# Causal mask for the row maxima: added by TensorE, one maximum pass for all heads of a bank

## The diff under test

`row_max` no longer adds the mask. TensorE writes the scores of a bank without closing the accumulation, then adds the triangle (0, or -1e30 above the diagonal) to the diagonal block of every head of the bank by one matmul more: a bf16 identity times the bf16 triangle, repeated over the heads. VectorE then takes the maxima of all heads of the bank with one `tensor_reduce`. The triangle and the identity are made in bf16 by two VectorE copies ahead of the loop. The second pass over the scores (`causal`) keeps its mask on VectorE.

```diff
--- before.py
+++ after.py
@@ -97,7 +97,9 @@
         ob = sb("ob", [P, C], F32)
         emb_sb = sb("emb_sb", [P, T], F32)
         mask_sb = sb("mask_sb", [P, T + P], F32)
-        mask_q_sb, mask_k_sb = mask_sb[:, 0:T], mask_sb[:, T:]
+        mask_q_sb, mask_k_sb = mask_sb[:, P:T], mask_sb[:, T:]
+        tri = sb("tri", [P, P], BF16)
+        idb = sb("idb", [P, P], BF16)
         warm = sb("warm", [P, 512], F16)
         table_out = sb("table_out", [P, 2], F16)
         idf = sb("idf", [P, P], F32)
@@ -172,7 +174,7 @@
         x_low = [sem(f"x_low{tt}") for tt in range(SUB)]
         proj_ready, qk_high, v_ready, v_kept = (
             sem("proj_ready"), sem("qk_high"), sem("v_ready"), sem("v_kept"))
-        bias_added = sem("bias_added")
+        bias_added, tri_ready = sem("bias_added"), sem("tri_ready")
         rope_done = [sem(f"rope_done{b}") for b in range(NB)]
         qk_low = [sem(f"qk_low{b}") for b in range(NB)]
         bits_ready, val_ready, w_high, w_low_first, w_low = (
@@ -654,15 +656,9 @@
                 b, g, f = fill(m)
                 dve.wait_ge(scores_ready, m // 2 + 1)
                 s = score_bank(m)
-                for n in range(HEADS if f == 0 else 2):
-                    if f == 0:
-                        h, qt, w = HEADS * g + n, 0, P
-                    else:
-                        h, qt, w = HEADS * g + 2 * (f - 1) + n, 1, T
-                    last = nc.vector.tensor_tensor_reduce(
-                        s[:, n * w:(n + 1) * w], s[:, n * w:(n + 1) * w], mask_q_sb[:, T - w:T], 1.0, -3e38,
-                        ALU.add, ALU.max, mx[:, b, qt, h:h + 1])
-                last.then_inc(max_taken, 1)
+                h, qt, heads = (HEADS * g, 0, HEADS) if f == 0 else (HEADS * g + 2 * (f - 1), 1, 2)
+                nc.vector.tensor_reduce(mx[:, b, qt, h:h + heads], s[:, :].rearrange("p (h k) -> p h k", h=heads),
+                                        mybir.AxisListType.X, ALU.max).then_inc(max_taken, 1)
 
             def shift(b):
 
@@ -743,6 +739,9 @@
             dve.wait_ge(const_in, 2 * 16)
             keep_v(0)
             keep_v(1)
+            dve.wait_ge(idh_in, 16)
+            nc.vector.tensor_copy(tri[:, :], mask_q_sb).then_inc(tri_ready, 1)
+            nc.vector.tensor_copy(idb[:, :], idh[:, :]).then_inc(tri_ready, 1)
             for n in range(NTILES):
                 if n in (SHIFT0, SHIFT1):
                     shift(n // SHIFT1)
@@ -862,8 +861,16 @@
                 for n in range(2 if f else HEADS):
                     for m in (2 * u, 2 * u + 1):
                         rows, i = head_rows(HEADS * fill(m)[1] + (2 * (f - 1) + n if f else n), KSCORE)
-                        last = mm(score_bank(m)[:, n * w:(n + 1) * w], qs[rows, b, i, T - P if f else 0:T if f else P],
-                                  ks[rows, b, i, 0:w], start=True, stop=True)
+                        mm(score_bank(m)[:, n * w:(n + 1) * w], qs[rows, b, i, T - P if f else 0:T if f else P],
+                           ks[rows, b, i, 0:w], start=n == 0, stop=False, skip_group_check=True)
+                heads = 2 if f else HEADS
+                if u == 0:
+                    pe.wait_ge(tri_ready, 2)
+                for m in (2 * u, 2 * u + 1):
+
+                    diagonal = score_bank(m)[:, :].rearrange("p (h k) -> p h k", h=heads)[:, :, w - P:w]
+                    last = mm(diagonal, idb[:, :], tri[:, :].unsqueeze(1).broadcast_to([P, heads, P]), start=False,
+                              stop=True, skip_group_check=True)
                 last.then_inc(scores_ready, 1)
 
             def transpose_shift(b):
```

## The computation

```python
# 16 heads of D = 16, T = 256 tokens
scores = jnp.einsum('bhqd,bhkd->bhqk', q, k) / np.sqrt(D)
causal = jnp.tril(jnp.ones((t, t), dtype=bool))
scores = jnp.where(causal, scores, -jnp.inf)
attn = jax.nn.softmax(scores, axis=-1)
out = jnp.einsum('bhqk,bhkd->bqhd', attn, v)
# beside it, on the same x: a feed-forward block with 4-bit weights
# (codes and scales are unpacked on chip), 256 -> 2048 -> 256
gate = xt @ Wg.T; up = xt @ Wu.T
out_ffn = (gelu(gate) * up) @ Wd.T
```

## Baseline

| | before |
|---|---|
| median of 3 runs | 129.99 us (129.39 to 130.1) |
| profiled execution, own time | 129.43 us |
| its span, slowest core | 127.7 us |
| span of the 8 cores | 125.5 to 127.7 us |
| mean granted TensorE clock | 0.932 to 0.946 |
| TensorE matmuls busy | 107.9 us, 85% |
| VectorE busy | 99.7 us, 78% |
| GpSimd busy | 67.1 us, 53% |
| ScalarE busy | 51.1 us, 40% |

### One profiled run, no edit

One profiled execution on the slowest core, in us unless ns is written; L12 is line 12 of the kernel. 1 busy time (PEld: TensorE's weight loads), 2 busy tenths in 40 slices (PEclk: granted clock), 3 DMA queues, 4 the chain that ended last, 5 costly groups with the idle time before them and its releaser, 6 DMA issues.

```text
span 127.7 us, 2324 instructions; the slowest of 8 cores (125.5 to 127.7 us)
## 1 busy us (share of the span) xinstructions
PE 107.9 (85%) x826; PEld 60.8 (48%) x826; DVE 99.7 (78%) x272; ACT 51.1 (40%) x91; POOL 67.1 (53%) x49
## 2 busy tenths in 40 slices
PE   6907999089994799998768947999999999999991
PEld 2305997034441234433223412335665556788980
DVE  4555981999999999999999999999989972302232
ACT  4048075212523124333313431239956965341120
POOL 7619505745979577865806969809942600222200
PEclk9985599958999779999999995899999999999999
DMA  2696658445599868991001585000000000000013
GB/s 94 138 286 209 186 112 219 169 158 144 86 178 296 140 130 155 238 227 44 3 0 17 119 207 159 6 0 3 4 5 0 3 5 0 0 0 5 0 53 111
DMA packets 10708, 12.47 MB, mean 98 GB/s; under 512 B 1384, under 2 KB 6440, under 8 KB 10696
## 3 DMA queue, kind: packets, MB, share of 16 engines
q1 hardware_dynamic: 10696, 12.33, 39.0%
HBM read 10.32 MB, written 1.97 MB: 96 GB/s over the span
## 4 chain that ended last, share of the span: by engine, by line
PE 40%; DVE 33%; issue 11%; DMA 11%; POOL 1%; ACT 1%; SPq 1%; DVEq 0%; POOLq 0%; ACTq 0%
PE bank L794 17%; PE bank L967 14%; DVE bits L603 7%; DVE W L618 6%; DVE bank L662 5%; DMA scale<-ws_scales 4%; DMA ws_scales<-sc 4%; DVE inter L683 3%; DVE bank L691 2%; DMA xs<-in_x 2%; DVE qk_space L640 2%; PE bank L865 2%; DVE mx L662 2%; PE bank L896 2%; PE bank L916 2%
## 5 line engine op out<-in xcount | busy, mean ns | idle before, releaser
L794 PE MATMUL bank<-xT,W 128*128 128x512 f16 x192 | 48.5, 409 | 3.7 <-issue 3.7
L372 POOL TENSOR_TENSOR W<-val,scale 128x1024 f16<-128x1024 f16 x11 | 23.9, 2171 | 26.5 <-DVE val L613 26.5
L794 PEld LDWEIGHTS bank<-xT,W 128*128 128x128 f16 x192 | 18.9, 104 | 29.3 <-issue 12.1
L967 PE MATMUL bank<-W 128*128 128x256 f16 x192 | 24.7, 273 | 0.0
L394 POOL TENSOR_TENSOR W<-inter,W 128x512 f16<-128x512 f32 x16 | 21.0, 1336 | 0.0
L662 DVE CUSTOM_DVE_ANT_0 bank<-bank,mask_sb 128x128 f32<-128x128 f32 (+1 forms) x64 | 20.6, 386 | 0.0
L471 ACT ACTIVATE gel<-bank 128x512 f32<-128x512 f32 x16 | 9.6, 597 | 26.3 <-PE bank L794 26.3
L967 PEld LDWEIGHTS bank<-W 128*128 128x128 f16 x192 | 17.5, 98 | 4.2 <-issue 1.9
L618 DVE TENSOR_TENSOR W<-val,scale 128x1024 f16<-128x1024 f16 x12 | 16.7, 1392 | 3.3 <-DMA scale<-ws_scales 3.2
L476 ACT ACTIVATE W<-inter 128x512 f16<-128x512 f32 x16 | 10.0, 626 | 15.0 <-DVE inter L683 15.0
L488 ACT ACTIVATE qk_space<-bank 128x512 f32<-128x512 f32 x24 | 13.2, 595 | 3.9 <-DVE bank L691 3.8
(11 more groups left out here) (69 smaller groups left out, 110.1 us busy)
## 6 DMA issues: line engine op xcount, KB each, us to landing
code<-in_codes SPq DMA_DIRECT2D x12, 256.0 KB, 6.8
scale<-ws_scales SPq DMA_DIRECT2D x12, 256.0 KB, 6.3
stack<-qk_space SPq DMA_DIRECT2D x4, 256.0 KB, 5.7
ks<-stack SPq DMA_DIRECT2D x12, 64.0 KB, 2.8
qs<-stack SPq DMA_DIRECT2D x12, 64.0 KB, 2.6
xs<-in_x SPq DMA_DIRECT2D x2, 256.0 KB, 3.8
w_space<-in_qkv_wT SPq DMA_DIRECT2D x1, 512.0 KB, 7.1
out<-res SPq DMA_DIRECT2D x4, 128.0 KB, 1.7
```

The source lines that it names most:

```text
L372: nc.gpsimd.tensor_tensor(W[:, :, 1, slice_cols(s)], val[:, s % 2, :, :].bitcast(F16), scale[:, s % SCALE_SLOTS, 1, :].unsqueeze(1).broadc ...
L794: last = mm(dst, lhs(a, pl), rhs(a, pr), start=start and n == 0, stop=stop and n == len(terms) - 1, skip_group_check=True)
L967: last = mm(out_sums(s4, tail), inter16(n, pl)[:, s4 // 2, (s4 % 2) * P:(s4 % 2 + 1) * P], W[:, par, pr, cols], start=n == 0 and s4 % 2 == ...
```

## A guess before measuring

VectorE mostly sets the gate/up loop's pace, TensorE close behind. 5.9 us less for maxima, about 0.4 us for copies, net 5.5, minus 1.8 us for mask matmuls: 3.7 us less, 126.3 us, range 124.3 to 129.2.

## Measured

New time over old: 0.9653, so faster.

| | before | after |
|---|---|---|
| median | 129.79 us (129.39 to 130.1, 4 runs) | 125.08 us (124.32 to 125.62, 4 runs) |
| ratio, 95% interval | | 0.9653 (0.9608 to 0.9699) |
| profiled execution: own time, slowest core's span | 129.43, 127.7 us | 125.62, 123.8 us |
| mean granted TensorE clock of the cores | 0.932 to 0.946 | 0.944 to 0.972 |
| VectorE busy, instructions | 99.7 us, 272 | 93.8 us, 170 |

The account below looks back on a forecast made before the run.

Parts of the forecast that it names:

- That VectorE, not TensorE, bounds the loop: Gate/up loop, about 36 to 87 us: VectorE has no idle time and mostly sets the pace, TensorE close behind.
- VectorE's saving: Row maxima in the gate/up loop: four-head banks from 1.00 to 0.60 us, two-head from 0.77 to 0.60, 5.9 us less.
- The copies: Two small VectorE copies ahead of the loop, where VectorE is also full: about 0.4 us added, net saving 5.5 us.
- The 1.8 us charged for TensorE's mask matmuls: 24 mask matmuls, some 3.6 us: most fit into TensorE's 7.6 us of waiting; 1.8 us shows, mainly at 42 to 55 us.
- The feared case: Reduction of a PSUM bank costs about 0.9 us instead of 0.60: 131.5 us; slower had chance 0.08.

## Review

### Why the prediction was right, and which terms were off

**Main cause.** VectorE's chain of instructions sets the pace of the gate/up loop, and the change takes 5.3 us of 19.7 us of row maxima from it, for 0.84 us of copies. From the first V to the first mask of the second pass, VectorE's stretch went from 58.48 to 54.46 us (mean of eight cores), 4.0 us, and everything behind it moved along: the median fell from 129.79 to 125.08 us, ratio 0.9653 (0.9608 to 0.9699). With VectorE's masked maxima put back and TensorE's mask matmuls kept, the kernel took 130.32 us beside 129.75 of the kernel before, the whole gain gone.

**That VectorE, not TensorE, bounds the loop: right.** TensorE's two slow stretches looked like part of the path: in the chain of waits of the kernel before, TensorE's matmuls stand from 42 to 55 us. VectorE had no idle time beside them, though, on seven of eight cores (0.8 us on core 3). With filler matmuls that kept the clock at its high level there, and nothing else changed, the kernel took 129.41 us beside 129.75 (ratio 0.9961), not 3 us less, though on three more cores than before a low stretch then stood at a later wait. What the prediction left out is that VectorE without a gap isn't VectorE at work: of its stretch of 58.5 us, for 11.2 us unpacking instructions were held until a GpSimd instruction beside them had ended, as the traces read (no run tried it). A chain that runs through one of two equally full engines says little about what a faster one would bring.

**VectorE's saving, forecast 5.9 us: measured 5.3.** The price of the new instruction was taken from another 512-column VectorE instruction that reads PSUM (0.60 us from start to start), and it was 0.60 us exactly. The old one was taken 2 to 3% too high: a pair of banks costs 1.95 us (four heads each) and 1.49 us (two heads each), not the 2.00 and 1.54 of the forecast. The first instruction of a series took 0.21 us to the next start, not 0.25, with 128 columns, and 0.35 us, not 0.38, with 256; and twice the 0.38 us that was read is 0.76 a bank, not 0.77. The Trainium skill, Vector Engine (DVE) Microarchitecture Reference, section "Measured stream behaviour on trn2", gives 1.0417 ns per column and about 75 ns per instruction; by that a 512-column pass would take an estimated 0.61 us, and the trace agrees with 0.60.

**The copies, forecast 0.4 us: measured 0.84.** The fp32 mask alone takes 0.74 us from start to start, the fp16 identity 0.10. On every core the identity's copy starts within 0.01 us of the end of a GpSimd multiplication, so much of the 0.74 us reads as being held behind it. Both stand ahead of the loop on the engine that sets the pace, and with them the net saving is 4.5 us, not 5.5.

**One pass over the bank or no mask: both count.** With the mask on TensorE but one reduction per head, the kernel took 127.15 us beside 129.75 (ratio 0.9784), and the maxima took 17.04 us a core against 19.72 before and 14.94 after. Per instruction the old form pays 0.25 us for 128 columns and 0.38 for 256, a bare reduction about 0.20 and 0.33, and a single pass over 512 columns 0.60. Dropping the mask operand and accumulator read saves 2.7 us, merging the heads another 2.1. In time the second step is less certain than in VectorE's sum: without it the traced stretch grew by 1.0 us where the medians differ by 2.

**The 1.8 us charged for TensorE's mask matmuls: this term was too high, and it isn't seen in the time at all.** The matmuls took what was forecast (3.6 us in all, 0.23 and 0.44 us a pair), and VectorE did wait for scores and masks: some 1.2 us on five cores, most of it in the 9 us behind their slow stretch of matmuls, and 0.15 us on the other three, 0.8 us in the mean. But no charge appeared. Put on the kernel with the old maxima the matmuls left the time where it was (1.0024, 0.9977 to 1.0071). Taken from the changed kernel they gave nothing back: 126.31 us, ratio 0.9714 (0.9660 to 0.9769), against 0.9653 with them. The traces show two reasons.

First, a wait for TensorE stood in for one for GpSimd. On the five cores that waited, VectorE's unpacking was held for 9.9 to 10.2 us, on the other three for 11.5 to 11.6, and without the mask matmuls for 11.5 to 11.6 us on every core. The prediction had no such term. This is read from the traces; no run moved GpSimd's work.

Second, it took the low clock of TensorE's slow stretches as given, while the change itself ended most of them. TensorE's wait ahead of its scores at tile 4 of the loop was 2.56 to 4.63 us before and is 2.18 us or less after; the one at tile 13 was 2.58 us on seven cores (1.62 on one) and is 0.37 to 1.65 us. Before, every core had one or two stretches of twelve matmuls in 4.0 to 5.3 us; after, five cores have one, at the first of the two places, and none has any later. The 192 matmuls of 128x512 went from 48.3 to 46.8 us as the mean of the cores. The Trainium skill, TensorE: Matmul & The Clock Gate, section "What's actually happening", says that a gate switches the engine between 1.2 and 2.4 GHz by how busy it has been; the rows agree, as every slow stretch in these two kernels stands right behind a wait of TensorE, of 1.88 us or longer before and 1.97 us or longer after.

The low clock cost little while VectorE was slower still (VectorE idled 0.8 us for scores on one core, 0.2 us or less on the others), and costs more with VectorE faster: the five cores that wait in the kernel after are the five that kept a slow stretch, and in the kernel without the masks it came back at tile 13 on three cores, where VectorE waited 0.89 to 1.19 us for the scores. That the mask matmuls pay for themselves by keeping TensorE busier is what these traces suggest; in time it is not established (the intervals overlap).

**The sum.** Forecast 5.5 - 1.8 = 3.7 us; measured 4.7 by the medians, 3.8 between the profiled executions and 4.0 in the traced stretch. With the terms as measured in that stretch: 5.3 - 0.84 = 4.5 us, less 0.5 us that hides in the maxima as waiting for scores and masks, 0.15 us more idle and 0.3 us more in the shift and the products, plus 0.55 us less in the unpacking, which is the held part. That the forecast lies so near is partly luck: the saving and the copies were 1.0 us too favourable together, the charge at least 1.0 us too unfavourable, and the part held behind GpSimd was not in the sum. The feared case, a reduction of 0.9 us a bank, did not occur.

**How far the gain could have gone.** With every mask matmul issued twice the kernel took 127.45 us beside 130.00, VectorE idled 2.25 us in the loop and TensorE hardly waited: 3.6 us more on TensorE is more than the balance bears. The two engines are near level after the change, and a further cut of VectorE's work alone will bring less than it removes. No run tried that.

### What to carry to other kernels

Where one engine shows no gap through a whole loop, price a change by that engine's start-to-start times, and take the price of a new instruction from one of the same width and source memory. Look at the same instruction in several places, too: where its time varies (0.78 or 3.23 us for a pair of `bits`), the surplus is a wait, and it can take up part of a saving or of a cost. Four reductions of 128 columns cost 0.80 us and one of 512 costs 0.60, so one pass over a bank with a split view is the first thing to try. Price the setup too if it lies on the same engine (0.84 us here). When work moves to an engine that waits, don't charge it at the low clock that goes with its waits: here it shortened them, and 3.6 us of new matmuls cost nothing that could be measured.

### What the hardware showed that was not expected

- In the kernels before and after, twelve matmuls of 128x512 took 2.76 us at the high clock and 4.0 to 5.3 us behind TensorE's longest waits (1.9 to 4.6 us), while waits of 1.57 and 1.64 us were followed by 2.75 us. It isn't sharp: behind 1.98 us one core was at the low level (4.44 us), behind 2.58 us another was not (2.76 us), and with the mask matmuls twice two cores kept the high level behind 3.23 us.
- `tensor_reduce` over a bank of 512 fp32 columns costs 0.60 us whether it gives two or four maxima: the split view is free.
- Removing work from an engine that isn't the pace did not help: without the 24 mask matmuls the low clock returned to TensorE at the step of tile 13 on three of eight traced cores, and those needed 1.5 to 2.3 us more for the stretch than the four best (0.9 us of the 2.3 was a wait for a DMA). The timed runs don't establish a loss.
- A copy of 128x128 fp32 to bf16 held VectorE for 0.74 us, one of fp16 to bf16 for 0.10 us. In all 40 traces of a core with these copies the first gave way within 0.01 us of the end of a GpSimd multiplication. Its price beside an idle GpSimd was not measured.
- VectorE's integer `bits` instructions (int32) and its `W` products took 0.34 to 0.60 us, or as long as a GpSimd instruction beside them lasted and 0.20 to 0.47 us more; the reductions from PSUM kept 0.60 us beside a working GpSimd.
